# Loads of the first x group issued by ScalarE instead of SyncE

### Which function is being tuned?

```python
# x: (8, 128, 512)
x = x + einsum('bsd,od->bso', x, W0) + bias0 + lora0(x, id0)      # rank 16
x = x + einsum('bsi,boi->bso', x, W1[id1])                        # one 512x512 matrix per sequence
y = masked row sum of x over the first length[b] features / length[b]
x = x + x * sigmoid(conv5(y))[:, :, None]                         # gate for each token
x = x + einsum('bsi,oi->bso', x, W3) + bias3 + scale[id3] * lora3(x, id3)
```

### What does the change do?

The four loads of x's first group move from SyncE's program to the head of ScalarE's, ahead of its first sigmoid and of the loads of the ids. What is loaded, into which tile and in which pieces, stays as it was; SyncE's other loads keep their order and close up.

```diff
--- before.py
+++ after.py
@@ -159,11 +159,6 @@
             def load_chunk(w_raw, w_dram, c, loaded):
                 sp.dma_start(w_raw[:, c, :], w_dram[:, c * D:(c + 1) * D]).then_inc(loaded[c], DMA)
 
-            def load_x_chunks(first, end, batches, loaded):
-
-                sp.dma_start(x_raw[0][:, batches, first:end, :].rearrange("p b c s -> p b (c s)"),
-                             xT[batches, :, first * S:end * S].rearrange("b p n -> p b n")).then_inc(loaded, DMA)
-
             def load_ab0(b):
                 which = sp.value_load(ids[0:1, 0, b:b + 1], min_val=0, max_val=ab0.shape[0] - 1)
                 if b == 4:
@@ -198,12 +193,8 @@
 
 
             sp.dma_start(w0_raw[:, 0, HALVES[1]], w0T[:, HALVES[1]]).then_inc(w0_first_loaded, DMA)
-            load_x_chunks(0, 1, PAIRS[0], x_first_loaded[0])
-            load_x_chunks(0, 1, PAIRS[1], x_first_loaded[1])
             sp.dma_start(w0_raw[:, 0, HALVES[0]], w0T[:, HALVES[0]]).then_inc(w0_loaded[0], DMA)
             load_chunk(w0_raw, w0T, 1, w0_loaded)
-            for k in range(2):
-                load_x_chunks(1, C, PAIRS[k], x_rest_loaded[k])
             sp.dma_start(half_of(w0_raw, 1), w0T[:, 2 * D:].rearrange("p (c n) -> p c n", c=2)).then_inc(w0_loaded[2], DMA)
             for k in range(2):
                 sp.dma_start(x_raw[1][:, 2 * k:2 * k + 2, :, :].rearrange("p b c s -> p b (c s)"),
@@ -293,6 +284,11 @@
 
         @block.scalar
         def _(act):
+            def load_x_chunks(first, end, batches, loaded):
+
+                act.dma_start(x_raw[0][:, batches, first:end, :].rearrange("p b c s -> p b (c s)"),
+                              xT[batches, :, first * S:end * S].rearrange("b p n -> p b n")).then_inc(loaded, DMA)
+
             def raise_x_half():
 
                 act.wait_ge(x_rest_loaded[1], DMA)
@@ -390,6 +386,10 @@
                     act.wait_ge(inv_length_ready, 1)
                 nc.scalar.activation(gate[:, b:b + 1], ps_conv[:, b:b + 1], ACT.Sigmoid, scale=inv_length[:, b:b + 1]).then_inc(gate_ready, 1)
 
+            for k in range(2):
+                load_x_chunks(0, 1, PAIRS[k], x_first_loaded[k])
+            for k in range(2):
+                load_x_chunks(1, C, PAIRS[k], x_rest_loaded[k])
             act.wait_ge(zero_ready, 1)
             nc.scalar.activation(gate[:, 0:1], zero[:, :], ACT.Sigmoid)
             for n, which in enumerate((id0, id1, id3)):
```

### What does the profiler show before the change?

The page is one execution under the profiler, slowest core; times in us unless marked ns, Lnnn a source line. Parts: engine busy times, 40 slices in busy tenths (PEclk is TensorE's granted clock), DMA queues, the critical chain, the costliest instruction groups (busy, mean ns, idle before and its releaser), DMA issues. The chain is left out here.

```text
span 95.7 us, 1622 instructions
## 1 busy us (share of the span) xinstructions
PE 88.3 (92%) x481; PEld 73.2 (76%) x481; DVE 74.9 (78%) x133; ACT 55.7 (58%) x102; POOL 41.6 (43%) x58
## 2 busy tenths in 40 slices
PE   5994999999999999799999999998999999999940
PEld 4782978889888988586888887885886887888820
DVE  2433969999799999999999989999399796707730
ACT  6112759914999999969547646653486633244200
POOL 2021392230276306049999908500399895200000
PEclk9999999999999999999999999999999999999999
DMA  1779999999950199999803870269914231200203
GB/s 42 224 176 402 393 398 403 315 402 395 386 209 10 53 313 197 397 406 423 326 8 130 255 286 0 106 164 311 389 53 124 87 89 57 110 0 7 110 0 110
DMA packets 8942, 19.78 MB, mean 207 GB/s; under 512 B 998, under 2 KB 2534, under 8 KB 8934
## 3 DMA queue, kind: packets, MB, share of 16 engines
q1 hardware_dynamic: 8688, 19.54, 58.1%
q0 software_dynamic: 96, 0.01, 0.4%
q10 hardware_dynamic: 150, 0.13, 0.4%
HBM read 17.58 MB, written 2.10 MB: 206 GB/s over the span
## 5 line engine op out<-in xcount | busy, mean ns | idle before, releaser
L453 DVE TENSOR_TENSOR w_lo<-w_raw,w_hi 128x1024 fp32r<-128x1024 f32 (+2 forms) x17 | 16.4, 972 | 1.5 <-ACT w_hi L318 0.7
L453 DVE TENSOR_TENSOR x_lo<-x_raw,x_hi 128x1024 fp32r<-128x1024 f32 (+2 forms) x18 | 15.3, 875 | 1.1 <-ACT x_hi L307 0.7
L268 POOL TENSOR_TENSOR w_raw<-w_raw,identity_halo 128x256 f32<-128x256 f32 x8 | 10.3, 1296 | 8.1 <-DMA w_raw<-w1T_dram 8.0
L784 PE MATMUL bank<-w_hi,x2T_hi 128*128 128x512 f32 x32 | 13.0, 405 | 0.0
L785 PE MATMUL bank<-w_lo,x2T_hi 128*128 128x512 f32 x32 | 12.6, 395 | 0.0
L268 POOL TENSOR_TENSOR x_raw<-x_raw,identity_halo 128x256 f32<-128x256 f32 x8 | 7.1, 900 | 10.1 <-DMA x_raw<-w1T_dram 10.1
L254 POOL TENSOR_TENSOR a_scaled<-ab_raw 128x64 f32<-128x64 f32 x8 | 6.5, 818 | 10.8 <-DMA ab_raw<-ab_dram 10.7
L385 ACT CAST x2T_hi<-bank 128x512 fp32r<-128x512 f32 x8 | 4.7, 588 | 8.4 <-PE bank L764 8.4
L791 PE MATMUL bank<-w_hi,x2T_lo 128*128 128x512 f32 x32 | 8.8, 395 | 0.0
L453 DVE TENSOR_TENSOR x2T_lo<-bank,x2T_hi 128x512 fp32r<-128x512 f32 x8 | 5.5, 686 | 3.7 <-ACT x2T_hi L385 3.7
L332 ACT CAST w_hi<-w_raw 128x1024 fp32r<-128x1024 f32 x8 | 8.3, 1049 | 0.0
(11 more groups left out here) (111 smaller groups left out, 224.4 us busy)
## 6 DMA issues: line engine op xcount, KB each, us to landing
w_raw<-w1T_dram SPq DMA_DIRECT2D x8, 512.0 KB, 7.0
x_raw<-w1T_dram SPq DMA_DIRECT2D x8, 512.0 KB, 6.5
ab_raw<-ab_dram SPq DMA_DIRECT2D x8, 288.5 KB, 4.8
out_dram<-w_raw SPq DMA_DIRECT2D x7, 256.0 KB, 2.0
w_raw<-ab_dram SPq DMA_DIRECT2D x6, 288.0 KB, 7.3
x_raw<-xT_dram SPq DMA_DIRECT2D x2, 512.0 KB, 8.2
w_raw<-w3T_dram SPq DMA_DIRECT2D x4, 256.0 KB, 7.5
x_raw<-xT_dram SPq DMA_DIRECT2D x2, 384.0 KB, 5.8
```

The source lines that it names most:

```text
L268: nc.gpsimd.tensor_tensor(d, d, identity.unsqueeze(1).broadcast_to([P, 2, P]), ALU.add).then_inc(w1_plus_i, 1)
L453: return nc.vector.tensor_tensor(out_, full, hi.bitcast(F32), ALU.subtract)
L784: nc.tensor.matmul(ps, hi[:, tokens(c)], w3_hi[:, c, :], start=(c == 0), stop=False)
```

### How fast was the old version?

| what | us |
|---|---|
| time, median of 3 runs (range) | 97.92 (97.86 to 98.18) |
| the profiled execution: its time / its span | 97.57 / 95.7 |
| TensorE matmul busy | 88.3 (92% of the span) |
| VectorE busy | 74.9 (78%) |
| ScalarE busy | 55.7 (58%) |
| GpSimd busy | 41.6 (43%) |

### What was expected?

Bound by TensorE over most of its span, by arrivals at the start. +0.85 - 0.7 - 1.39 gave about -1.3 us, small waits before the third chunk about 0.1 more: 96.5 us, range 95.4 to 98.2.

### What happened to the run time?

Slower: a run takes 1.3% more time than it did.

The changed kernel takes 98.59 us (98.45 to 98.82, six runs) against 97.89 us (96.93 to 98.56, six runs of the kernel before): a ratio of 1.0133, with a 95% interval of 1.0091 to 1.0174. This ratio is formed from fast runs; the quotient of the two medians, which take in all runs, is 1.007. Its profiled execution spans 96.6 us against 95.7.

The account below looks back on a forecast made before the run.

Parts of the forecast that it names:

- I expect the 1.39 us wait to close: Ahead of the first layer's second chunk: TensorE's wait for the rest of x goes, counted as -1.39 us.
- The adapter ids now queue behind x, but what they release is needed well after 18 us: Early loads on ScalarE's queue: ids issued after x cost nothing; no size was given.
- VectorE and ScalarE have room early: Early part of the kernel: both engines have room, so TensorE's shift of about -1.3 us should reach the end.
- late ScalarE start: Kernel start: table load after the four x issues, so w0's rounding and TensorE start 0.85 us later.
- The first chunk hides most of that: First layer's first chunk: some 0.7 us of waiting inside it absorbs most of the 0.85 us later start.
- strongest other way: Early loads: queues share one rate, nothing closes, ScalarE's late start passes to the end: 98.8 us; slower overall given 0.17.

### Why was the prediction wrong?

The prediction was 96.5 us, faster, and the kernel took 98.59 us, 1.3% slower.

**The main cause.** TensorE began the third chunk of layer 0 1.31 us later (13.72 us against 12.41) and never made it up: it was still 1.31 us late at 26.68 us and 1.23 us late at its last matmul (92.94 against 91.71), since it was busy for 24.00 of the 24 us from 16 to 40. Two things made it late: x landed later though it was issued earlier, and the first chunk ran at a slow pace. As to x, both queues run on the same DMA engines (between 8.2 and 11.6 us x's queue took 23.8% and SyncE's 78.9% of the 16 engines' time), so SyncE's transfers came forward among x's and took their turns. Over the first 10 us the DMA moved 247 GB/s instead of 217, but the bytes that were wanted first landed later: the first of x was rounded at 4.57 us instead of 3.67, the last pair at 11.61 instead of 9.69. With SyncE's second group of x held back until x's last pair had landed, that pair was rounded at 9.96 us again and the third chunk began at 13.15, which shows that it was the competing transfers that had delayed it. The slow pace of the first chunk is told below; with ten warm-up matmuls instead of seven it went, and the third chunk began at 13.17. With both edits the third chunk began at 12.06, earlier than in the kernel before. The two kernels with the group held back were slower all the same (100.88 and 100.98 us), because what was held back came too late in its turn. The Trainium skill, in "DMA: Bandwidth & Descriptors", section "Issuing engines are not separate DMA queues", says that transfers started by different engines run on the same 16 DMA engines and interleave, and that several issuers save only sequencer time; this trace agrees, with 0.30 MB for x's queue and 1.02 MB for SyncE's between 8.2 and 11.6 us, in the stretch in which TensorE came to wait for x.

**The step that failed: "I expect the 1.39 us wait to close."** That is TensorE's wait for the rest of x ahead of the second chunk, counted as -1.39 us in the sum. It took an earlier issue for an earlier landing. The issue was indeed over by 2.79 us instead of 4.10, and no wait stands ahead of the second chunk any more, but only because the first chunk ran from 4.92 to 10.09 us; another 0.40 us went on the last pair, so the third chunk started 1.31 us later, where the forecast had it about 1.3 us earlier.

**"The adapter ids now queue behind x, but what they release is needed well after 18 us" was wrong for ScalarE and VectorE.** The adapters went out at 12.01 us instead of 7.05, the DMA ran at 194 instead of 399 GB/s from 10 to 16 us, and the two engines, which round the adapters in their fixed order from about 16 and 17 us on, waited for them time and again until 19 us; VectorE had done 29.71 us of work at 40 us instead of 31.40. TensorE, late itself, had to wait only 0.15 us for VectorE near 40 us. So in this kernel the late ids are a second limit that lies close behind the first. Putting only the ids late into the kernel before, with x left on SyncE and the adapters out at 13.40 us, made it 3.2% slower (100.85 us). With ten warm-up matmuls TensorE's delay grew from 0.76 us at the third chunk to 1.37 at its last matmul; with the ids loaded from GpSimd's queue as well (adapters out at 10.47 us instead of 12.35), it stayed at 0.57 and 0.59.

**"VectorE and ScalarE have room early" was wrong.** The kernel before already had TensorE wait 0.52 us for VectorE at 39.47 us, so up to there VectorE had no more room than TensorE. With ten warm-up matmuls TensorE gained 0.55 us at the third chunk, waited 0.85 us for VectorE at 40.92, and its last matmul started no earlier (93.08 us against 92.94). With the second group of x held back and ten warm-ups, the third chunk started 0.35 us earlier than in the kernel before, and the kernel took 100.98 us.

**The late ScalarE start was sized well and did not matter.** The rounding of w0 was forecast 0.85 us later and came 0.96 us later (4.22 against 3.26). But with the table load put first again, it came no sooner (4.36 us), since w0 itself landed late, and TensorE still started at 4.91; the time was 99.12 us.

**"The first chunk hides most of that" was wrong too.** The prediction counted 0.7 us of waiting inside the first chunk that a later start would use up. (The chunk's own stretch in the kernel before is 4.25 to 7.70 us; the 3.66 us also hold the end of the warm-ups.) In the changed kernel nothing was hidden: the chunk began 0.67 us later and the second chunk 1.00 us later. Its matmuls ran at half pace up to 8.8 us: two successive ones of 512 columns started 0.42 us apart (8.39 and 8.81 us), where the kernel before needed 0.23. In the kernel with ten warm-ups, in which TensorE did not stand idle from 4.45 to 4.92 us, the pace was full and the second chunk started at 8.95 us instead of 10.09; of these 1.14 us 0.55 were left at the third chunk, the rest went into waiting for the late x.

**What was right.** The strongest other way, that two queues only share one rate, was given 98.8 us, close to the 98.59 measured. The mechanism of sharing was right, but the price came from the late start of ScalarE, which is not how it came about; that the figures agree is luck.

**What stays open** is what the late ids cost in the changed kernel itself. With the ids loaded from GpSimd's queue and nothing else it took 97.85 us (ratio 1.0030, interval 0.9991 to 1.0069; by plain medians 0.45% above the kernel before, against 0.7%), but the one execution that was profiled took 98.20 us and was 0.97 us late at its last matmul, so no trace shows where that gain arose. With the adapters early (5.45 us, ids from SyncE) and the third chunk at 14.04 us the kernel was still 1.0% slower, so a late start alone is enough as well. Why the first chunk kept the slow pace is open too: that the 0.47 us of idle time did it is argued, not shown.

### What carries over to other kernels?

Here a second issuing queue brought more bytes out early (247 against 217 GB/s over the first 10 us), but not the bytes that were wanted first: when transfers from two queues compete, ask which bytes will land later, and keep everything that is wanted first ahead of everything that is wanted later. Look for the small load at the tail of a queue on which a second stream of issues hangs; here three id loads decided when the adapters went out. Before counting a shorter wait on the busiest engine as gain, check that the second busiest, here VectorE, gets its data earlier too.

### What did the runs show of the hardware that was not expected?

TensorE's full clock came 4.6 us later. In every kernel here the warm-up matmuls of 512 columns start 0.43 us apart, the 1.2 GHz level (512 / 0.43 = 1.2 columns a ns), against 0.23 us at the 2.4 GHz level. In the kernel before, the trace's first record of the granted clock, at the full level, begins at 4.44 us. In the changed kernel, where TensorE idled 0.47 us behind the warm-ups, it begins at 9.05, and the matmuls agree: they start 0.42 us apart up to 8.81 us (8.39 and 8.81) and 0.23 us apart from 9.16 on (9.16 and 9.39). The clock column of a stretch reads 1.00 also ahead of the first record, so at the start of a span it is to be read together with the distance between matmuls. The first record begins late too in the changed kernel with the table load put first (10.47) and with the second group of x held back (9.96), in both of which TensorE's first matmul behind the warm-ups starts at 4.91. With ten warm-up matmuls it begins at 5.19, and with the ids loaded by SyncE, where TensorE idled 0.30 us behind the warm-ups, at 4.52.

In the changed kernel with the ids loaded from GpSimd's queue the full level was there from 4.26 us. TensorE then idled 1.08 us until 5.50, and the stretch from 8 to 12 us shows a fall:

```profile
8.00:12.00 4.00, 4.00 (x18) 3.42 (x17) 1.56 (x4) 0.90 (x3) 2.39 (x5) 0.61 1.02 377
```

There the granted clock is 0.61, and matmuls of 512 columns start 0.43 us apart (8.27 and 8.70).

GpSimd's queue was no quick way past the others either: the ids issued there from 1.72 us landed 6.2 to 6.7 us after their issue, and SyncE's next transfer went out at 10.57 us. Issued by SyncE behind a single piece of w0, from 1.21 us, they were there when SyncE came to read them at 4.5 us.
